# Expert tiles in three stages, each tile added to a sum in memory by indirect DMA

## The edit

The 16 token tiles are routed in three groups: all 8 of batch 0, then units 2 and 3 of batch 1. Regions and counts are now shared by both batches. The experts run in three stages with tiles 0 to 8, 9 to 16 and 17 to 38: the first two take only tiles that are certainly full with the rows placed so far (16 x 128 rows can leave 8 experts at most 7 tiles short, hence 9, then 17), and the last takes the rest, 39 tiles in all. Stage 3 needs the rows of group 2. Each row carries its token number, its two experts and its two gates in 8 further words; a tile's output is multiplied by its gate and added by an indirect DMA to the token's row in `sum_d`, to which `x` is copied beforehand, one add behind the other. The result is copied from `sum_d` to the output. The zeros of `rows_d` now carry row numbers past the tokens. The diff, cut:

```diff
-HALF_TILES = 2 * PLACE_TILES + E - 1
-MOE_TILES = B * HALF_TILES
+GROUPS = [(0, 8, 0), (8, 4, 1), (12, 4, 1)]
+STAGES = [9, 17, 2 * B * S // P + E - 1]
+MOE_TILES = STAGES[-1]
+RW = D + 8
...
 # SP
-                sp.wait_ge(y_ready, m + 1)
-                sp.dma_start(dst, row_out[par]).then_inc(y_stored[par], 16)
+            def keep_x(g):
+                i0, n, b = GROUPS[g]
+                sp.wait_ge(var4_ready, g + 1)
+                sp.dma_start(sum_d[i0 * P:(i0 + n) * P, :].rearrange("(i p) d -> p i d", p=P), x[:, i0:i0 + n, :]).then_inc(x_kept[g], 16)
...
+            def load_rows(m):
+                if m in (0, *STAGES):
+                    g = sum(m >= hi for hi in STAGES)
+                    sp.wait_ge(tiles_ready, 1 + g)
+                    sp.wait_ge(scattered[g], 32 * GROUPS[g][1])
...
-            for n in range(0, NT, 2):
-                sp.wait_ge(folded, 2 * (n + 2))
-                sp.dma_start(out.rearrange("(i p) d -> p i d", p=P)[:, n:n + 2, :], x[:, n:n + 2, :]).then_inc(stored, 16)
+            for k in range(2):
+                sp.wait_ge(y_stored[k], 16 * ((MOE_TILES + 1 - k) // 2))
+            for k in range(4):
+                n = slice(k * B * S // 4, (k + 1) * B * S // 4)
+                sp.dma_start(out[n, :], sum_d[n, :]).then_inc(stored, 16)
 # POOL
-            for b in range(B):
-                pool.wait_ge(out_slots_ready, b + 1)
-                pool.wait_ge(y_stored[0], 16 * ((last + 1) // 2))
-                pool.wait_ge(y_stored[1], 16 * (last // 2))
-                for n in range(NTB):
-                    for k in range(2):
-                        pool.indirect_dma_start(out=back[:, n, k, :], out_offset=None, in_=outs_d[b], ...)
+            def add_rows(m):
+                pool.wait_ge(y_ready, m + 1)
+                if m > 0:
+                    pool.wait_ge(y_stored[(m - 1) % 2], 16 * ((m + 1) // 2))
+                token = row_token[:, m % SLOTS:m % SLOTS + 1].bitcast(U32)
+                pool.indirect_dma_start(out=sum_d, out_offset=bass.IndirectOffsetOnAxis(ap=token, axis=0),
+                                        in_=row_out[m % 2], in_offset=None, compute_op=ALU.add).then_inc(y_stored[m % 2], 16)
+            rstd_rows(0)
+            scatter_rows(0)
+            rstd_rows(1)
+            add_rows(0)
+            add_rows(1)
+            scatter_rows(1)
+            for m in range(2, 13):
+                add_rows(m)
+            rstd_rows(2)
+            for m in range(13, 16):
+                add_rows(m)
+            scatter_rows(2)
+            for m in range(16, MOE_TILES):
+                add_rows(m)
 # DVE
             def take_rows(m):
                 dve.wait_ge(row_turned, m + 1)
+                nc.vector.tensor_scalar(row_token[:, slot].bitcast(I32), row[:, META:META + 1], float(B * S), None, ALU.add)
+                nc.vector.scalar_tensor_tensor(row_match, row[:, META + 1:META + 3], owner_f[:, m:m + 1], row[:, META + 3:META + 5],
+                                               ALU.is_equal, ALU.mult, accum_out=row_gate[:, slot])
                 nc.vector.tensor_copy(row_t, pf[:, 0, 0:D]).then_inc(row_t_ready, 1)
...
-                nc.vector.tensor_tensor(row_out[par], y_acc[par], bias_y[:, bass.ds(e * D, D)], ALU.add).then_inc(y_ready, 1)
+                nc.vector.tensor_tensor(row_out[par], y_acc[par], bias_y[:, bass.ds(e * D, D)], ALU.add).then_inc(y_added, 1)
+                dve.wait_ge(y_added, m + 1)
+                nc.vector.tensor_scalar(row_out[par], row_out[par], row_gate[:, slot], None, ALU.mult).then_inc(y_ready, 1)
 # PE, behind the rounds of the last unit
-            expert_tile(EARLY)
-            rho_turn(L)
-            expert_tile(EARLY + 1)
-            expert_tile(EARLY + 2)
-            expert_tile(EARLY + 3)
-            rows4_turn(L, 0)
-            rows4_turn(L, 1)
-            m = EARLY + 4
-            up_next(m, m % 2)
-            router(L)
-            down(m, m % 2)
-            m = EARLY + 5
-            up_next(m, m % 2)
-            ranks(L)
-            down(m, m % 2)
-            for m in range(EARLY + 6, HALF_TILES - 2):
-                expert_tile(m)
+            expert_tile(11)
+            rho_turn(2)
+            expert_tile(12)
+            expert_tile(13)
+            expert_tile(14)
+            rows4_turn(2)
+            up(16)
+            router(2)
+            down(15)
+            ranks(2)
+            down(16)
+            turn_rows(17)
+            up(17)
+            turn_rows(18)
+            for m in range(17, MOE_TILES):
+                expert_tile(m)
```

More of the change, by code:

```diff
@@ L98, in build @@
         rho_rows = words(UN)
-        gates3 = words(NTU * 2)
-        dots = words(NT * 4)
+        gates3 = words(NG * 4)
+        dots = words(NG * 4)
         logits = words(NT * E)
-        picks = words(2 * NT)
+        picks = words(2 * NG)
         slots = words(2 * NT)
@@ L107, in build @@
         pick_p = words(NT * E)
-        pick_e = words(2 * NT)
-        place_f = words(2 * NT)
-        slots_out = words(2 * NT)
+        token_no = words(NT)
+        owner_f = words(MOE_TILES)
+        row_token = words(SLOTS)
+        row_gate = words(SLOTS)
+        row_match = words(2)
+        done_e = words(E)
         start = words(E)
-        shift_e = words(E)
         count = words(E)
[L114 to L118, removed]
+        place0 = words(E)
+        bn4 = words(NG * 6)
+        stat4 = words(NG * 2)
+        var4 = words(NG)
+        rstd4 = words(NG)
         carrier = words(1)
@@ L201, in build @@
         bias_y = words(E * D, gap0 + 2 * FF)
[L202 to L207, removed]
+        rows_w = [words(GROUPS[g][1] * RW, gap0 + 2 * FF + E * D + at * RW).rearrange("p (i d) -> p i d", i=GROUPS[g][1])
+                  for g, at in ((0, 0), (1, NG), (2, 0))]
+        move0 = gap0 + 2 * FF + E * D + (NG + NTU) * RW
+        row_in = [words(RW, move0 + k * RW) for k in range(2)]
+        row_out = [words(D, move0 + 2 * RW + k * D) for k in range(2)]
+        row_t = words(D, move0 + 2 * RW + 2 * D)
+        assert move0 + 2 * RW + 3 * D <= front0 + E * DC * FF
         rho_back = [words(2 * UN, feat0 + u * DC * UN).rearrange("p (k n) -> p k n", k=2) for u in range(UNITS)]
-        rows4 = [words(NTU * D, feat0 + u * DC * UN).rearrange("p (i d) -> p i d", i=NTU) for u in range(UNITS)]
-        zero_rows = rho_rows[:, 0:D]
+        zero_rows = rho_rows[:, 0:RW]
         assert NT * M + DC * B * M <= PH * NE
@@ L464, in _, with load_w1 @@
[L464 to L469, removed]
+            def load_w1(m):
+                if m in (0, *STAGES):
+                    sp.wait_ge(tiles_ready, 1 + sum(m >= hi for hi in STAGES))
+                e = sp.value_load(owner_i[:, m:m + 1], min_val=0, max_val=E - 1)
+                sp.dma_start(w1[m % 2], t["w1"][bass.ds(e, 1), :, :].rearrange("e p n -> (e p) n")).then_inc(w1_in[m % 2], 16)
@@ L470, in _ @@
+            load_w1(0)
+            load_w1(1)
+            load_rows(0)
+            load_rows(1)
+            keep_x(1)
             sp.wait_ge(row_turned, 1)
-            load_rows(2, 0)
+            sp.wait_ge(row_t_ready, 1)
+            load_rows(2)
             sp.wait_ge(hid_made, 2)
-            load_w1(2, 0)
+            load_w1(2)
             sp.wait_ge(row_turned, 2)
[L475 to L491, removed]
@@ L492, in _ @@
-            for n in range(0, NT, 2):
-                sp.wait_ge(folded, 2 * (n + 2))
-                sp.dma_start(out.rearrange("(i p) d -> p i d", p=P)[:, n:n + 2, :], x[:, n:n + 2, :]).then_inc(stored, 16)
-            sp.wait_ge(stored, 16 * NT // 2)
+            sp.wait_ge(row_t_ready, 2)
+            load_rows(3)
+            for m in range(MOE_TILES):
+                expert_tile(m)
+                if m in ROUND_AT:
+                    rho_round(UNITS - 1, ROUND_AT.index(m) + 1)
+                    if m == ROUND_AT[-1]:
+                        rho_load(UNITS - 1)
@@ L553, in _, with rstd_rows @@
             pool.wait_ge(zeroed, 16)
[L554 to L559, removed]
+            def rstd_rows(g):
+                n = GROUPS[g][1]
+                pool.wait_ge(var4_ready, g + 1)
+                nc.gpsimd.tensor_tensor(rstd4[:, 0:n], var4[:, 0:n], neg_half[:, 0:n], ALU.pow).then_inc(rstd4_ready, 1)
@@ L778, in _ @@
+            gelu(11)
+            attend_exp(2)
+            gelu(12)
+            attend_gates(2)
+            for m in range(13, 17):
+                gelu(m)
+            picks_exp_of(2)
+            for m in range(17, MOE_TILES):
+                gelu(m)
         @block.vector
@@ L818, in _ @@
                 v.then_inc(ones_set, 1)
-            for b in range(B):
-                nc.vector.tensor_scalar(place0[b], iota16[:, 0:E], float(PLACES), float(REGION * b), ALU.mult, ALU.add)
+            nc.vector.tensor_scalar(place0, iota16[:, 0:E], float(PLACES), None, ALU.mult)
+            nc.vector.memset(done_e, 0.0)
             nc.vector.memset(count, 0.0)
```

(237 more changed lines are left out.)

474 lines of the change are left out of this document (179 added, 295 removed).

## The program it belongs to

```python
h = jnp.tanh(txt_proj[:, None, :, :] + feat_proj[:, :, None, :] + b[None, None, :, :][..., 0, :])
rho = jnp.einsum('bftd,d->bft', h, w[:, 0])
...
att = jax.nn.softmax(rho, axis=-1)
...
return w_s * features + b_s
...
router_probs = jax.nn.softmax(x_flat @ router_w.T, axis=-1)
top_k_probs, top_k_idx = jax.lax.top_k(router_probs, TOP_K)
top_k_probs = top_k_probs / (top_k_probs.sum(axis=-1, keepdims=True) + 1e-08)
cw = (jax.nn.one_hot(top_k_idx, E, dtype=x.dtype) * top_k_probs[..., None]).sum(axis=1)
for e in range(E):
    h = new_gelu(x_flat @ w1[e].T + b1[e])
    out_e = h @ w2[e].T + b2[e]
    output = output + cw[:, e:e + 1] * out_e
...
x = x + jnp.tanh(g_xattn[1]) * _L1_xattn_ref(_layernorm(x, axis=-1), ...)
x = x + jnp.tanh(g_ffn[1]) * _L1_ffn_ref(_layernorm(x, axis=-1), ...)
```

## The kernel as it stood

| | before |
|---|---|
| time, median of 3 | 1535.83 us (1534.87 to 1540.24) |
| profiled execution: its time / its span | 1534.48 us / 1532.6 us |
| PE / DVE / ACT / POOL busy | 84% / 66% / 68% / 7% |
| granted TensorE clock, whole span | 0.905 of full |
| 1000 to 1120 us: PE busy in 40 us, clock | 26.91, 31.84, 23.66; 0.66, 0.65, 0.66 |
| 1120 to 1240 us: PE and ACT busy in 40 us | 39.74 or more; 39.99 or more |
| 1240 to 1480 us: PE busy in 40 us, clock | 40.00 in each; 1.00 |
| 1480 to 1533 us: PE busy in 53 us | 22.41 |

### One profiled run, no edit

The page is one execution under the profiler, slowest core; times in us unless marked ns, Lnnn a source line. Parts: engine busy times, 40 slices in busy tenths (PEclk is TensorE's granted clock), DMA queues, the critical chain, the costliest instruction groups (busy, mean ns, idle before and its releaser), DMA issues.

```text
span 1532.6 us, 26788 instructions
## 1 busy us (share of the span) xinstructions
PE 1280.5 (84%) x8916; PEld 822.7 (54%) x8917; DVE 1015.6 (66%) x2280; ACT 1049.6 (68%) x1807; POOL 111.7 (7%) x177
## 2 busy tenths in 40 slices
PE   4677777788888888888888887767599999999992
PEld 2456555444544544545435443322266679999991
DVE  3488999889999989999989988656710025121212
ACT  0233343499999799999979999988799973333230
POOL 1000000000000000000000000002220001030004
PEclk9678888699999999999989999866689999999996
DMA  6940000000000000000000000060233344664543
GB/s 217 364 151 0 0 0 0 0 1 3 3 1 3 0 12 3 0 2 2 0 11 2 3 3 3 1 258 30 90 134 125 120 137 164 215 231 173 187 154 116
DMA packets 54266, 111.88 MB, mean 73 GB/s; under 512 B 6952, under 2 KB 42152, under 8 KB 46632
## 3 DMA queue, kind: packets, MB, share of 16 engines
q1 hardware_dynamic: 49528, 101.91, 19.2%
q0 software_dynamic: 3072, 8.39, 1.6%
q10 hardware_dynamic: 1584, 0.53, 0.2%
HBM read 80.04 MB, written 30.67 MB: 72 GB/s over the span
## 4 chain that ended last, share of the span: by engine, by line
DVE 34%; PE 33%; ACT 18%; issue 11%; POOL 2%; DMA 1%; ACTq 0%; DVEq 0%; SPq 0%; POOLq 0%
ACT arena L655 15%; PE pa L1946 8%; PE pf L1965 8%; PE pr L1754 3%; DVE arena L1053 3%; DVE arena L917 2%; DVE arena L1058 2%; DVE arena L1090 2%; DVE arena L1079 2%; PE pf L1740 2%; PE pa L1693 2%; DVE arena L1103 2%; ACT arena L732 1%; DVE arena L920 1%; PE pf L1699 1%
## 5 line engine op out<-in xcount | busy, mean ns | idle before, releaser
L655 ACT ACTIVATE arena<-arena 128x512 f32<-128x512 f32 x1248 | 778.0, 733 | 56.7 <-PE pr L1754 34.9
L1754 PE MATMUL pr<-arena 128*32 128x512 f32 x2496 | 355.6, 658 | 56.0 <-ACT arena L655 53.5
L732 ACT ACTIVATE arena<-pa,arena 128x128 f32<-128x128 f32 x368 | 105.1, 410 | 156.9 <-PE pa L1946 156.4
L1754 PEld LDWEIGHTS pr<-arena 128*32 128x32 f32 x2496 | 64.7, 114 | 222.5 <-ACT arena L655 147.4
L1946 PEld LDWEIGHTS pa<-arena 128*128 128x128 f32 x1472 | 171.9, 193 | 12.8 <-issue 10.1
L1946 PE MATMUL pa<-arena 128*128 128x128 f32 x1472 | 174.7, 277 | 0.6 <-DVE arena L1480 0.6
L1965 PE MATMUL pf<-arena 128*128 x736 | 168.2, 380 | 0.0
L1965 PEld LDWEIGHTS pf<-arena 128*128 128x128 f32 x736 | 135.7, 189 | 27.1 <-issue 9.2
L1480 DVE COPY arena<-pf 128x256 f32<-128x256 f32 x46 | 19.6, 426 | 158.0 <-PE pf L1935 154.7
L1488 DVE TENSOR_TENSOR arena<-pf,arena 128x256 f32<-128x256 f32 x46 | 19.6, 426 | 147.5 <-PE pf L1965 145.4
L593 ACT ACTIVATE arena<-arena 128x1232 f32<-128x1232 f32 x32 | 39.2, 1225 | 52.9 <-DVE arena L920 52.8
(11 more groups left out here) (266 smaller groups left out, 1743.4 us busy)
## 6 DMA issues: line engine op xcount, KB each, us to landing
arena<-in_w SPq DMA_DIRECT2D x54, 1024.0 KB, 5.0
rows_d<-arena SPq DMA_DIRECT2D x1, 16640.0 KB, 55.7
arena<-rows_d SPq DMA_DIRECT2D x46, 128.0 KB, 4.1
outs_d<-arena SPq DMA_DIRECT2D x46, 128.0 KB, 2.0
arena<-in_x SPq DMA_DIRECT2D x2, 1024.0 KB, 12.0
out<-arena SPq DMA_DIRECT2D x8, 256.0 KB, 2.4
rho_d<-arena SPq DMA_DIRECT2D x64, 20.0 KB
arena<-rho_d SPq DMA_DIRECT2D x4, 320.0 KB, 3.3
```

What stands on the lines that cost most here:

```text
L655: nc.scalar.activation(ring[:, k % RING, :], feat_t[:, u, c, :], ACT.Tanh, bias=col).then_inc(h_ready, 1)
L732: v = nc.scalar.activation(hid_t[par][:, n], hid_acc[:, n], ACT.Gelu_apprx_tanh, bias=bias_up[:, bass.ds(e * FC + f, 1)])
L1754: v = mm(pr[32 * j:32 * j + 32, :], window[:, c, 31 - r:63 - r], ring[:, kk % RING, :], start=r == 0 and c == 0, stop=last)
```

## A guess before measuring

TensorE was taken to bound the kernel from the end of the last unit's tanh rounds on, through the chain of expert tiles; 1535.8 - 51 - 11 + 22 - 3 = 1493 us, between 1468 and 1520.

## On the chip

The kernel needs nearly the same time, 0.28% more.

| | before | after |
|---|---|---|
| median of 20 runs | 1538.36 us (1534.19 to 1540.24) | 1540.52 us (1538.6 to 1547.35) |
| ratio after / before | | 1.0028, 95% interval 1.0019 to 1.0036 |
| span of the profiled execution | 1532.6 us | 1537.6 us |
| PE / DVE / ACT / POOL busy | 84 / 66 / 68 / 7% | 81 / 65 / 67 / 9% |

Seven tiles fewer, and a kernel that is not faster: some 2 us slower. The profile after shows first where TensorE stopped being full. Windows of the changed kernel; columns: window, its length, busy us (instructions) of TensorE, of its weight loads, of VectorE, ScalarE and GpSimd, then the granted TensorE clock, the DMA share and GB/s.

What follows compares the result with a forecast made beforehand.

Steps and rivals of the forecast that it cites:

- Seven tiles at 7.26 us, 51 us less: From up(12) on, TensorE saves all seven tiles at 7.26 us from tile to tile: 51 us less.
- The end, 11 us less: After the last down product, one add and a copy replace mostly sixteen gathers: some 19 us, not 30.2, 11 less.
- A gap of 22 us ahead of stage 3: Before stage 3, TensorE idles some 20 us for places, scatters, landing and row load, plus 2 for a fallen clock.
- The ordered adds hidden: In the expert tiles, each add's issue and landing takes 3.5 to 6.5 us, under 7.26 us, so costs nothing.
- The change reaches up(12) at the same place of the order, so all seven tiles that it saves fall into this stretch: At up(12), 1237.17 us before: TensorE's order up to there is unchanged, so the full 51 us is saved afterwards.
- The strongest way named to the other side: At the last 26 tiles, ordered adds of 9.5 us cost 58 us more, near 1551 us; slower by over 0.5%: 0.09.
- Three groups in place of four, 3 us less: During the tanh rounds, routing three groups instead of four may give 3 us back.

Runs made afterwards that it cites:

- four variants: Changed kernel with round stores two tiles later, 1510.53 us; stage 3 freed of the last group, 1526.94 us; both, 1499.83 us; stores and exponential later, 1496.09 us.
- the last variant: Changed kernel with round stores behind tiles 2, 6 and 10 and the last group's exponential and gate tanh one tile later on ScalarE: 1496.09 us.

## Looking back

### Why the prediction was wrong

The forecast was 1493 us, 1468 to 1520, and faster; measured were 1540.5 us, 0.28% slower than before. The main cause of the measured outcome is the place of three stores in SP's program, those of the tanh rounds' results: SP waited there for the end of a tanh round while the next experts' weights stood behind in its queue. Moving these stores alone to the last tile of each round took the changed kernel from 1540.5 to 1510.5 us, ratio 0.9823 to the kernel before.

**Seven tiles at 7.26 us, 51 us less: right.** From up(17), the up product of tile 17, with which stage 3 begins, to the end of the last down product the kernel took 163.6 us and not 214.2, 50.6 less, at a pitch of 7.26 us in both kernels. (A down product that moved ahead of up(17) takes 3.5 us off this stretch, and the slow restart behind the gap adds about as much.)

**The end, 11 us less: right in kind, too small by 3.6.** Behind the last down product 15.6 us follow, not 30.2, so 14.6 less: the last add with its two VectorE steps took 5.9 us (6 allowed), the copy to the output 9.7, where the forecast of 19 us in all had left some 13 for it.

**A gap of 22 us ahead of stage 3: right in size, one link was not in it.** Between tiles 16 and 17 TensorE did nothing for 18.8 us, and the up product after it took 6.66 us in place of 3.57. The chain that had been forecast (places, scatters, landing, a row load) accounts for 15.7 of the 18.8. The other 3.1 are a wait for `w1` of tile 17: SP issued this load at 1353.08, behind the row load of tile 17 and its wait for the scatters (6.6 us), though the buffer had been free from 1321.6 on and the tile's expert was known at 1344.4. With stage 3 laid out early, and the last group's rows not waited for (this leaves out the experts' share of the last 512 tokens), the stretches from up(12) on took 18.7 us less; that kernel came to up(12) 8.0 us later, 5.1 of them from VectorE's work moved into an earlier round, so the whole took only 13.6 us less. The gap eats over 40% of what seven tiles give, but it was forecast, and is not why the forecast failed.

**The ordered adds hidden: right.** An add lands 3.8 us (median) after its issue begins, inside the forecast of 3.5 to 6.5 and under the pitch of 7.26; GpSimd waited 347.8 us for outputs to add. Edits that left the adds alone took the kernel to 1496 us. The strongest way named to the other side, adds of 9.5 us each, is not what happened.

**"The change reaches up(12) at the same place of the order, so all seven tiles that it saves fall into this stretch": this step failed.** The same place of TensorE's order was taken for the same time. The order of the other two queues that feed it was not read, and both had been changed.

- SP: 30.0 us. Before, the stores of rounds 1 to 3 stood behind the last tile that TensorE does in each round, and SP waited there for 5.1 us in all. In the changed kernel they stood two tiles earlier, and SP waited 108.2 us. At the start of each following stretch TensorE then waited for `w1`: 6.13, 5.82 and 11.93 us; each time it went on 5.1 to 6.3 us after the issue of a load that had stood behind a store. These waits are 23.9 us; the rest of the 30 is about what the up products that follow them took longer, 5.95, 6.43 and 6.01 us rather than some 3.7 (7.3 us in sum). The Trainium skill, page "DMA: Bandwidth & Descriptors", section "Anatomy of one DMA — SWDGE (gpsimd) path", says of DMA engines at large that "any semaphore wait happens on the issuing sequencer before dispatch"; for SP, whose DMAs are not of that section's path, the trace agrees: with a wait at its head SP issued nothing for 37 us, though the buffer of the next load was free for the last 26 of them.
- ScalarE: 14.4 us. The softmax exponential of the last group of tokens stood ahead of gelu(12), the GELU of tile 12, and its gate tanh ahead of gelu(13); in the kernel before each stood one tile later. So the experts' next up products waited for the group's chain through TensorE, VectorE and ScalarE: 5.94 and 3.83 us with the stores already moved, and then ran 5.50 and 5.44 us rather than 3.7. With both put one tile later as well, the kernel took 1496.1 us, not 1510.5. The rival, that the chain is only as long as it was and the time would be lost again ahead of stage 3, fell: the waits there were 19.7 us, and 19.2 without this edit.

**Three groups in place of four, 3 us less: not seen, and small.** At the end of round 1, ahead of the late stores, the changed kernel was 1.2 us behind, not 3 ahead. One trace does not fix this better than to some 3 us: at the end of round 0 the traces of the changed kernel and its four variants, whose code is the same up to there, lie 3.4 us apart.

By this account 1493 + 30.0 + 14.4 + 4.2 - 3.6 = 1538.0 us, where 1540.5 were measured; the sum started from 1535.8 us for the kernel before, whose median over 20 runs is 1538.4. One reading of a row was wrong as well: the product at 1237.17 was up(11), and up(12) began at 1248.53. No term of the sum hung on it.

With both orders mended the three stages and the adds take 1496.1 us, 0.9733 of the kernel before, 3 us above what had been forecast; that they come so near is in part luck, as the end gave 3.6 us more and the three groups 4.2 us less than their terms. What was not tried is a shorter gap ahead of stage 3, which still costs some 19 us; issuing `w1` of tile 17 ahead of that tile's row load might take 3 to 4 us off it (an estimate from the waits of 3.1 and 4.1 us for this load in the changed kernel and in the last variant).

### What to carry to other kernels

When a change alters how many tiles run inside a loop of other work, every engine's program has its own copy of that interleaving: check for each queue, not only for the bounding engine, that a wait stands behind all that was ready earlier and is needed sooner. A wait that shows "issue" as its releaser on the bounding engine is read on the queue that feeds it: look for the load that landed just before, and for what stood ahead of it. A gap among SP's instructions as long as a round (37 us here) was such a wait in front.

### What the runs showed of the hardware

An indirect DMA that adds in memory cost GpSimd 1550 ns to issue and landed 3.8 us after the issue began (median of 39, 128 KB each), where the plain scatters took 961 ns and 2.4 us in the kernel before (128 KB each), 960 ns and 2.5 us in the changed one (132 KB). The Trainium skill's page "DMA: Bandwidth & Descriptors", in the section "Anatomy of one DMA — SWDGE (gpsimd) path", gives a fit of 2.0 us plus the bytes over 436e3 for DMAs from GpSimd; for 128 KB that is 2.3 us, an estimate from that page. The scatters agree with it; the adds took 1.5 us more than the estimate.

In the changed kernel each longer idle stretch of TensorE from 1120 us on cost more than its length. After waits of 3.8 to 19 us the next up product took 5.95 to 6.66 us, where it takes 3.57 in a stretch with a granted clock of 1.00; the windows with such waits show a clock between 0.80 and 0.91, a mix of the two levels of 1.2 and 2.4 GHz.
